# Edge mask as a product on TensorE, high butterfly stages moved from GpSimd to VectorE, squares and absolute values shared with ScalarE

## The chip, the cores and the metric

The program runs on the 8 cores of one Trainium2 chip, each core with its own share of the queries and no traffic between the cores. The metric is the device time in microseconds of the slowest core. Times and profile are read from one profiled execution; the page and the trace are those of its slowest core, core 6.

## The reference

One transformer layer on x of shape 1 x 2048 x 128. Attention has 16 heads of 8 numbers each: an amplitude softplus(x W) divided by its root mean square over the head, and a phase pi * tanh(x W). Queries and keys are amplitude * cos(phase) and amplitude * sin(phase), the score of a pair is the sum of both products, scaled per head, masked causally:

```
scores = (einsum(q_cos, k_cos) + einsum(q_sin, k_sin)) / sqrt(8) * exp(score_log_scale)
attn   = softmax(where(tril, scores, -inf));  out = (attn @ v) @ Wo.T
x = layernorm(x + out);  x = layernorm(x + ffn(x))
```

The feed-forward part is x W_exp + b (128 to 512), nine butterfly stages, a bias, an exact gelu, nine more butterfly stages and W_con (512 to 128). All butterfly stages are linear, so both weight matrices can be multiplied by them ahead of the tokens.

## The kernel before

Each core takes every eighth token as a query (256 queries) and all 2048 keys. Input columns stand as 256 queries and 2048 keys in five **units** of up to 512 columns (`UNITS`, the last has 256). Every engine has one program in order, and semaphores join them; the order is written out by hand.

**Before attention** each unit is projected on TensorE (`amplitudes`, `phases`), goes through softplus (ScalarE Exp and Ln; VectorE `bound` and `softplus`), is squared on VectorE (`square`, L901), summed per head on TensorE, turned into 1/rms on ScalarE (`rms`), spread over the rows by TensorE (`spread`, L395), multiplied in on VectorE (`normalise`, L914 and L915), has its sines made (`absolute_phase` L906 on VectorE, `sines` L672 and L673 on ScalarE), is multiplied (`turn`, L927) and split into a high and a low f16 part (`split_hi` L931, `split_lo` L935). Transfers then place the parts in the tile `kq`: thirty of them from the queue of SP (L352), four with the queries from GpSimd's (`place_queries`, L767). Units 0 to 4 hold key tiles 0 and 1, 2 to 5, 6 to 9, 10 to 13, and 14 and 15. The value projections of units 0 to 3 are made before attention too (`early`, L405; copied by VectorE, L945).

**Attention** is a loop over 42 slots. A slot is one tile of 128 keys and 2 to 8 pairs of heads; key tile kt meets only queries from 16 kt on. For slot n TensorE writes scores into two PSUM banks (`scores`, L489), ScalarE takes one exponential of both (L696), VectorE sets the causal edge, the first 16 query columns of each head, to zero (`mask`, L1079), and TensorE adds the product with the values and a column of ones (`values`, L520), `LAG` slots after the scores. There are two pairs of score banks, so scores(n) wait for exponential n - 2. Slots 8, 24, 34 and 40 are the first that need units 1, 2, 3 and 4.

**Beside the loop** stand the steps of the feed-forward weights. The table `STEPS` says after which slot TensorE does each (`step`); VectorE copies its result out at a slot of its own (`feed_forward_beside`). The weights' four low stages and three middle stages are made as small matrices on GpSimd (`lo_stage`, `mid_stage`, through `fly`, L319 and L322), widened (`widen_lo` L780, `widen_mid` L784) and multiplied in on TensorE (`up_lo`, `up_mid` L426, `down_mid`, `down_lo` L434). The two high stages of each matrix (`hi_stage`, L811 and L813) are elementwise on 512 columns, on GpSimd: those of the down matrix before `down_mid`, those of the up matrix after `up_mid`. VectorE's program in the loop is, per slot, the mask and then what `units_beside` and `feed_forward_beside` name for this slot.

**After attention** (`finish`) the second half of the queries is turned, multiplied with Wo, added and normalised, and both halves go through the hidden layer (L457, L595), gelu on ScalarE (L705, L708), and the output product (`y` L462 and L598).

`keep_warm` issues matmuls on zeros that nothing reads. The program has a second branch for large score scales; the page shows the first one, with one exponential per slot.

## Time and profile before

| | us |
|---|---|
| three timed runs, median | 118.03 (117.67 to 119.21) |
| the profiled execution | 117.08 |
| its span on core 6, the slowest | 115.1 |
| spans of the 8 cores | 112.1 to 115.1 |
| TensorE busy | 88.2 (77% of the span) |
| VectorE busy | 67.3 (58%) |
| ScalarE busy | 58.9 (51%) |
| GpSimd busy | 46.4 (40%) |

The span runs from the first to the last instruction of one core; the execution's time is that of the whole device call and is 2.0 us longer. Matmuls are pipelined and overlap in the records, so TensorE's busy time is no measure of how near it is to its peak. No engine is busy throughout: what matters is which wait ends last in each stretch.

### The profile page before, as it was taken

What the parts mean: (1) busy time and instruction counts of PE and PEld (TensorE: products, weight loads), DVE (VectorE), ACT (ScalarE), POOL (GpSimd) and SP (SyncE); (2) the same over time, 40 slices, a digit from 0 to 9 for tenths busy, and PEclk for the clock granted to TensorE, in tenths of its full rate; (3) what the DMA queues carried; (4) which work ended last, traced back from release to release, by engine and by line L of the source; (5) the groups of instructions that cost most, each with busy time, mean ns of one, the idle gap of its engine ahead of it and who ended that gap; (6) DMA issues with size and microseconds to landing.
All of it is one profiled execution on the core that took longest, in us unless ns stands there. A gap on an engine that the chain in (4) does not pass through costs nothing.

```text
span 115.1 us, 2938 instructions; the slowest of 8 cores (112.1 to 115.1 us)
## 1 busy us (share of the span) xinstructions
PE 88.2 (77%) x990; PEld 49.6 (43%) x992; DVE 67.3 (58%) x144; ACT 58.9 (51%) x85; POOL 46.4 (40%) x84
## 2 busy tenths in 40 slices
PE   3899989779995499579899943999896676449700
PEld 2465421239994113233344412454564455339600
DVE  4226994089981597999887986113474355443320
ACT  0407645986770966367777650535975570032200
POOL 4002318889997889999102993000000002010110
PEclk9999999965799958999999999559999999975595
DMA  1988998720342027033334241000000000000110
GB/s 24 253 207 219 246 173 116 188 70 6 95 115 68 0 52 208 20 85 97 91 77 127 79 110 26 6 0 0 6 0 6 3 6 6 0 0 0 30 25 14
DMA packets 9091, 8.21 MB, mean 71 GB/s; under 512 B 1584, under 2 KB 8112, under 8 KB 9072
## 3 DMA queue, kind: packets, MB, share of 16 engines
q1 hardware_dynamic: 8368, 7.44, 27.4%
q10 hardware_dynamic: 576, 0.27, 1.3%
q0 software_dynamic: 128, 0.26, 0.8%
q8 instruction: 10, 0.16, 0.7%
q14 instruction: 9, 0.07, 0.2%
HBM read 3.12 MB, written 0.13 MB: 28 GB/s over the span
## 4 chain that ended last, share of the span: by engine, by line
PE 30%; DVE 17%; issue 15%; POOL 12%; DMA 11%; ACT 6%; SPq 4%; POOLq 1%; DVEq 1%; ACTq 0%
DMA hi_sb<-hi_coef 9%; PE ps_o L520 7%; PE ps_s L489 6%; ACT prob L696 6%; DVE prob L1079 5%; POOL fly_b L319 4%; POOL fly_a L319 3%; PE ps_m L520 3%; POOL lo_mat L322 3%; DVE parts L931 2%; PE ps_m L434 2%; DVE trig L927 2%; SPq L329 2%; PE ps_m L462 2%; DMA kq<-parts 2%
## 5 line engine op out<-in xcount | busy, mean ns | idle before, releaser
L696 ACT ACTIVATE prob<-ps_s 128x1024 f32<-128x1024 f32 (+10 forms) x42 | 35.2, 862 | 24.4 <-PE ps_s L489 24.3
L1079 DVE SCALAR_TENSOR_TENSOR prob<-prob,keep 128x64 f32<-128x64 f32 (+3 forms) x42 | 17.8, 428 | 21.5 <-ACT prob L696 18.9
L520 PE MATMUL ps_o<-prob,v_ext 128*9 128x256 f32 (+7 forms) x256 | 19.2, 372 | 1.5 <-DVE prob L1079 1.5
L489 PE MATMUL ps_s<-kq 64*128 64x256 f16 (+15 forms) x256 | 16.0, 234 | 4.2 <-DMA kq<-parts 2.6
L865 POOL TENSOR_TENSOR rstd<-lnv,minus_half 128x1 f32<-128x1 f32 x4 | 2.3, 578 | 38.4 <-DVE lnv L984 38.4
L489 PEld LDWEIGHTS ps_s<-kq 64*128 64x128 f16 x256 | 7.0, 96 | 13.2 <-issue 11.1
L401 PE MATMUL ps_s<-zeros 128*128 128x256 bf16 x40 | 6.5, 322 | 1.9 <-DVE zeros L1186 1.9
L520 PEld LDWEIGHTS ps_o<-prob,v_ext 128*9 128x9 f32 x256 | 4.6, 90 | 7.8 <-issue 6.5
L520 PE MATMUL ps_m<-prob,v_ext 128*9 128x128 f32 (+7 forms) x256 | 6.1, 226 | 2.0 <-issue 1.8
L381 PE MATMUL ps_s<-xT_sb,w_sb 128*128 128x512 f32 (+1 forms) x12 | 7.0, 731 | 0.6 <-DMA w_sb<-w_in 0.6
L660 ACT ACTIVATE soft<-soft 128x512 f32<-128x512 f32 (+1 forms) x5 | 2.9, 587 | 7.3 <-DVE soft L889 7.3
L927 DVE TENSOR_TENSOR trig<-trig,amp 128x1024 f32<-128x1024 f32 (+1 forms) x5 | 6.5, 1308 | 0.2 <-DVE amp L915 0.2
L319 POOL TENSOR_TENSOR fly_a<-lo_mat,lo_sb 128x64 f32<-128x64 f32 x8 | 3.8, 479 | 5.2 <-DMA hi_sb<-hi_coef 4.2
L906 DVE SCALAR_TENSOR_TENSOR trig<-trig 128x512 f32<-128x512 f32 (+1 forms) x5 | 3.5, 734 | 4.0 <-ACT trig L667 4.0
L935 DVE TENSOR_TENSOR parts<-trig,parts 128x1024 f16<-128x1024 f32 (+1 forms) x5 | 5.7, 1132 | 0.0
L401 PEld LDWEIGHTS ps_s<-zeros 128*128 128x128 bf16 x40 | 4.4, 113 | 2.9 <-issue 1.8
L889 DVE TENSOR_SCALAR soft<-ps_s 128x512 f32<-128x512 f32 x4 | 2.7, 686 | 4.6 <-PE ps_s L381 4.6
L811 POOL TENSOR_TENSOR hi_a<-up_feat,hi_sb 128x516 f32<-128x516 f32 x2 | 2.5, 1254 | 7.2 <-DVE up_feat L1082 7.0
L319 POOL TENSOR_TENSOR fly_b<-lo_mat,lo_sb 128x64 f32<-128x64 f32 x8 | 5.1, 636 | 0.0
L931 DVE CAST parts<-trig 128x1024 f16<-128x1024 f32 (+1 forms) x5 | 5.0, 994 | 0.1
L520 PEld LDWEIGHTS ps_m<-prob,v_ext 128*9 128x9 f32 x256 | 3.9, 90 | 2.6 <-issue 2.1
L434 PE MATMUL ps_m<-down_feat,lo_wide 128*128 128x128 f32 x8 | 2.8, 454 | 2.7 <-DVE down_feat L1006 2.7
(147 smaller groups left out, 157.7 us busy)
## 6 DMA issues: line engine op xcount, KB each, us to landing
kq<-parts SPq DMA_DIRECT2D x20, 128.0 KB, 2.4
kq<-zeros SPq DMA_DIRECT2D x2, 576.0 KB, 13.5
xT_sb<-xT SPq DMA_DIRECT2D x4, 256.0 KB, 6.0
kq<-parts SPq DMA_DIRECT2D x10, 64.0 KB, 2.0
lo_sb<-lo_coef SPq DMA_DIRECT2D x1, 512.0 KB, 8.5
up_feat<-up_x SPq DMA_DIRECT2D x1, 258.0 KB, 15.0
w_sb<-w_in ACTq DMA_DIRECT2D x2, 128.0 KB, 5.2
down_feat<-down_x SPq DMA_DIRECT2D x1, 256.0 KB, 10.7
```

Source lines behind the costliest of these rows:

```text
L319: ins = eng.tensor_tensor(pairs(t), pairs(y)[:, :, i:i + 1, :].broadcast_to([P, nb * nf // (2 * stride), 2, stride]), w[:, :, first:first ...
L381: ins = pe.matmul(bank[:, a:a + cols.stop - cols.start], w_sb[:, 2 * kind + is_key, :], xT_sb[:, cols], start=True, stop=True)
L401: pe.matmul(bank[:, 0:NQ], zeros[:, 0:P], zeros[:, 0:NQ], start=True, stop=True)
L434: ins = pe.matmul(m[:, i * D:(i + 1) * D], wide[:, 1, i, :], down_feat[:, i, :], start=True, stop=True)
L489: ins = pe.matmul(ps_s[:, 2 * s + j, col:col + w], kq[of, g, NQ + kt * P:NQ + (kt + 1) * P], kq[of, g, EDGE * kt:NQ], start=(i == 0), stop ...
L520: ins = pe.matmul(of_sums, v_ext[:, kt, h, :], prob[:, sl.n % NPROB, at:at + sl.w], start=False, stop=final)
L696: ins = act.activation(prob[:, sl.n % NPROB, 0:2 * sl.span].rearrange("p (b q) -> p b q", b=2), ps_s[:, 2 * s:2 * s + 2, 0:sl.span], ACT.E ...
L906: dve.scalar_tensor_tensor(out=trig[:, 0, c], in0=trig[:, 1, c], scalar=-1.0, in1=trig[:, 1, c], op0=ALU.mult, op1=ALU.max).then_inc(phase ...
L927: dve.tensor_tensor(trig[:, :, c], trig[:, :, c], amp[:, None, c].broadcast_to([P, 2, WIDTH[u]]), ALU.mult).then_inc(turned, 1)
L931: dve.tensor_copy(parts[:, u, 0, :, 0:WIDTH[u]], trig[:, :, UNITS[u]]).then_inc(parts_split, 1)
L935: dve.tensor_tensor(parts[:, u, 1, :, 0:WIDTH[u]], trig[:, :, UNITS[u]], parts[:, u, 0, :, 0:WIDTH[u]], ALU.subtract).then_inc(parts_split, 1)
L1079: dve.scalar_tensor_tensor(out=e, in0=e, scalar=PROB_TOP, in1=keep[:, None, :].broadcast_to([P, 2 * sl.used, EDGE]), op0=ALU.min, op1=ALU. ...
```

## The change

- **Edge mask.** In the branch shown, `mask` leaves VectorE. After the score products of a slot, two more f16 products (one for each half of the rows) add mask_keys times mask_cols to the 16 edge columns of every head. mask_cols is 60000 where row mod 16 is the column, mask_keys is -60000 where the key lies after that query. `values` then waits for the exponential alone. `LAG` goes from 3 to 2. The other branch keeps the old mask.
- **High stages.** `hi_stage` goes from GpSimd to VectorE, unchanged in its operations: four calls, at slots 3 and 9 (down matrix) and 18 and 20 (up matrix).
- **ScalarE** squares units 0 and 1 and takes the absolute value of the phases of units 3 and 4.
- **Loads.** One semaphore each for low, middle and high coefficients in place of one for all three; GpSimd's low stages wait for the low ones alone. One more load, lead_rows (128 x 128 f32, 64 KB), ahead of lead.
- **Order.** `spread` of units 3 and 4 becomes a step of the loop (slots 0 to 2). Value projections of units 1 and 3 move ahead of the spreads on TensorE and ahead of the absolute values on VectorE. normalise(2) goes behind unit 1's split, which now runs in one piece. Warm-up matmuls: 9 in place of 6, then 12, 12 and 24 in place of 20 and 20. In `finish`, hidden(0) and y(0) go ahead of waits for VectorE.

```
-LAG = 3
+LAG = 2
+MASK_UP = 60000.0
-STEPS = ((("value4",), 5, 0), (("up_lo", 0), 7, 1), ...
+STEPS = ((("spread", 3), 0, 0), (("spread", 4), 2, 1), (("value4",), 4, 0), (("up_lo", 0), 7, 1), ...
-V_ORDER = (1, 0, 3, 2)
-WARM = 20
+V_ORDER = (1, 3, 0, 2)
+WARM = 12
+SQUARES_BY_SCALAR, SQUARES_BY_VECTOR = (0, 1), (2, 3, 4)
+ABS_BY_VECTOR, ABS_BY_SCALAR = (0, 1, 2), (3, 4)
...
# SP's queue
+            sp.dma_start(lead_rows_sb[:, :], lead_rows).then_inc(lead_loaded, 16)
             sp.dma_start(lead_sb[:, :], lead).then_inc(lead_loaded, 16)
...
# TensorE, scores(sl, mask_here)
                 if sl.n == 0:
                     pe.wait_ge(pool_placed, 16 * n_pool_places)
                     pe.wait_ge(kq_zeroed, 16 * (XROWS - MAXROW))
-                    pe.wait_ge(normed, 3)
+                    pe.wait_ge(normed, 1)
+                    pe.wait_ge(v_taken, 2)
+                    pe.wait_ge(mask_ready, 1)
...
+                if mask_here:
+                    for j in (0, 1):
+                        of = slice(HALF * j, HALF * (j + 1))
+                        edge = ps_s[:, 2 * s + j, 0:sl.span].rearrange("p (i q) -> p i q", q=w)[:, :, 0:EDGE]
+                        ins = pe.matmul(edge, mask_keys[of, :], mask_cols[of, None, :].broadcast_to([HALF, sl.used, EDGE]), start=False, stop=True)
                 ins.then_inc(scores_ready, 1)
...
-                pe.wait_ge(masked, sl.n + 1)
+                pe.wait_ge(exp_done if mask_here else masked, sl.n + 1)
...
# TensorE, finish
                 ins.then_inc(end_made, 1)
+                step(("hidden", 0), 0)
                 pe.wait_ge(end_taken, 1)
...
-                step(("hidden", 0), 0)
+                step(("y", 0), 0)
                 pe.wait_ge(x1_ready, 2)
                 pe.transpose(ps_s[:, 1, 0:P], x1[:, 1, :], ident[:, :]).then_inc(end_made, 1)
-                step(("y", 0), 0)
                 pe.wait_ge(end_taken, 3)
...
# GpSimd
-                pool.wait_ge(coef_loaded, 16 * 3)
+                pool.wait_ge(lo_loaded, 16)
...
             place_queries()
+            pool.wait_ge(mid_loaded, 16)
...
-            for bit in (1, 0):
-                hi_stage(1, down_feat[:, :, :], bit, down_hi_done)
...
# VectorE, beside the exponentials
                 if n == 0:
                     turn(1)
+                    split_hi(1)
+                    split_lo(1)
+                    normalise(2)
...
+                if n == 3:
+                    dve.wait_ge(hi_loaded, 16)
+                    dve.wait_ge(ffn_loaded, 16 * 2)
+                    hi_stage(1, down_feat[:, :, :], 1, down_hi_done)
                 elif n == 8:
                     take_up("up_lo", 0)
+                elif n == 9:
+                    hi_stage(1, down_feat[:, :, :], 0, down_hi_done)
...
+                elif n == 18:
+                    hi_stage(0, up_feat[:, :, :], 0, up_hi_done)
+                elif n == 20:
+                    hi_stage(0, up_feat[:, :, :], 1, up_hi_done)
...
                 for sl in slots:
-                    mask(sl)
                     if with_units:
                         units_beside(sl.n)
+                    else:
+                        mask(sl)
                     feed_forward_beside(sl.n)
```

## Rows read from the trace of the kernel before

**Rows 1.** Busy time by stretch: from, to, length, then engines, granted clock, DMA.
```profile
37.00:96.50 59.50, 47.62 (x817) 22.89 (x820) 38.62 (x76) 36.44 (x43) 24.25 (x29) 0.91 0.18 48
...
40.00:44.50 4.50, 4.39 (x35) 0.93 (x34) 3.62 (x10) 3.19 (x4) 3.78 (x8) 0.62 0.37 95
...
71.00:78.70 7.70, 7.70 (x70) 3.65 (x70) 1.00 (x4) 3.09 (x4) 0.00 (x0) 0.56 0.01 2
```

**Rows 2.** Chain that ended last, to the first scores: start us, us, what.
```profile
5.79 10.90 DMA hi_sb<-hi_coef
...
32.93 0.75 POOL kq L767
33.69 1.05 POOL kq L767 x2
34.74 1.91 DMA kq<-parts
36.64 0.35 issue
36.99 0.41 PE ps_s L489 x4
```

**Rows 3.** Timeline of TensorE in the loop: start us, us, operation, idle before.
```profile
48.48 0.37 PE L489 MATMUL ps_s<-kq 64*128 64x224 f16 x4 [1.30 <-DMA kq<-parts]
...
58.33 0.54 PE L520 MATMUL ps_o<-prob,v_ext 128*9 128x208 f32 x8
58.80 0.49 PE L426 MATMUL ps_m<-up_feat,mid_wide 128*128 128x129 f32 x2
59.22 0.34 PE L489 MATMUL ps_s<-kq 64*128 64x192 f16 x4
59.49 0.54 PE L520 MATMUL ps_o<-prob,v_ext 128*9 128x208 f32 x8
...
70.97 0.46 PE L434 MATMUL ps_m<-down_feat,lo_wide 128*128 128x128 f32 x2 [2.68 <-DVE down_feat L1006]
...
92.64 0.36 PE L489 MATMUL ps_s<-kq 64*128 64x16 f16 x16
92.93 1.25 PE L520 MATMUL ps_m<-prob,v_ext 128*9 128x64 f32 x86
95.95 0.54 PE L520 MATMUL ps_m<-prob,v_ext 128*9 128x32 f32 x42 [1.78 <-issue]
```

**Rows 4.** Who waited for whom: us in total, times, longest us.
```profile
PE ps_o L520 <- DVE prob L1079: 1.5, 3, 0.8
...
PE ps_m L449 <- DVE attnT L1025: 1.1, 1, 1.1
...
PE ps_m L445 <- DVE attn L1014: 0.9, 1, 0.9
...
PE ps_m L426 <- DVE v_ext L945: 0.6, 1, 0.6
```

**Rows 5.** Timeline of VectorE, same columns as rows 3.
```profile
16.68 0.68 DVE L901 TENSOR_TENSOR soft<-amp 128x512 f32<-128x512 f32 x1
...
28.53 1.34 DVE L935 TENSOR_TENSOR parts<-trig,parts 128x1024 f16<-128x1024 f32 x1
...
38.80 1.21 DVE L927 TENSOR_TENSOR trig<-trig,amp 128x1024 f32<-128x1024 f32 x1
...
67.58 1.16 DVE L1129 TENSOR_TENSOR out_bias_sb<-out_bias_sb 128x128 f32<-128x128 f32 x1
```

**Rows 6.** Groups of instructions of the page: busy, mean ns, idle before.
```profile
L1079 DVE SCALAR_TENSOR_TENSOR prob<-prob,keep 128x64 f32<-128x64 f32 (+3 forms) x42 | 17.8, 428 | 21.5 <-ACT prob L696 18.9
...
L489 PE MATMUL ps_s<-kq 64*128 64x256 f16 (+15 forms) x256 | 16.0, 234 | 4.2 <-DMA kq<-parts 2.6
```

**Rows 7.** Timeline of TensorE after the loop.
```profile
102.82 0.45 PE L591 MATMUL ps_s<-ident,x 128*128 128x128 f32 x1 [1.63 <-DVE x L990]
103.22 2.05 PE L462 MATMUL ps_m<-down_feat,hidT 128*128 128x128 f32 x8
105.06 1.92 PE L595 MATMUL ps_s<-x1T,up_w 128*128 128x128 f32 x8
```

**Rows 8.** Timeline of VectorE after the loop, first row of x1T's second half.
```profile
103.37 0.29 DVE L1042 COPY x1T<-ps_s 128x128 f32<-128x128 f32 x1 [0.70 <-PE ps_s L591]
```

More of the change, by code:

```diff
@@ L131, in pieces @@
     def pieces(s):
-        return PIECES.get(s[0], 1)
+        return 1 if s == ("spread", NU - 1) else PIECES.get(s[0], 1)
     after = {n: [] for n in range(last + LAG + 1)}
@@ L415, in step @@
                 m = fill(s) if i == 0 else ps_m[:, misc[s][0], :]
-                if k == "value4":
+                if k == "spread":
+                    n = WIDTH[s[1]] // pieces(s)
+                    ins = spread(m, s[1], n * i, n * (i + 1))
+                elif k == "value4":
                     ins = make_value(m, NU - 1, i)
@@ L549, in attention @@
                     if n <= last:
-                        scores(slots[n])
+                        scores(slots[n], with_units)
                     if n >= LAG:
-                        values(slots[n - LAG])
+                        values(slots[n - LAG], with_units)
                     for s, i in after[n]:
-                        if with_units or s[0] != "value4":
+                        if with_units or s[0] not in ("spread", "value4"):
                             step(s, i)
@@ L642, in _ @@
                 early()
-                for i in range(pieces(("value4",))):
-                    step(("value4",), i)
+                for early_step in (("spread", 3), ("spread", 4), ("value4",)):
+                    for i in range(pieces(early_step)):
+                        step(early_step, i)
                 row_maxima()
@@ L725, in _ @@
             tanh(4)
-            for u in range(2, NU):
-                sines(u)
+            absolute_phase(3)
+            sines(2)
+            sines(3)
+            absolute_phase(4)
+            sines(4)
             act.wait_ge(flag_ready, 1)
@@ L855, in _ @@
                 pool.wait_ge(max_stored, 16 * NMAX * QT * 2)
-            for i in (0, 1):
-                b, k = misc["up_mid", i]
-                pool.wait_ge(misc_free[b], k + 1)
-            for bit in (0, 1):
-                hi_stage(0, up_feat[:, :, :], bit, up_hi_done)
             for i, t in enumerate(NORMS):
@@ L949, in values, with hi_stage, pairs @@
                     free(("value4",), ins)
+            def hi_stage(d, x, bit, done):
+                n = x.shape[2]
+                o_step, i_step = 2 - d, 1 + d
+                def pairs(t):
+                    return t.rearrange("p (h l) f -> p h l f", l=2)
+                shape = [P, 2, 2, n]
+                ta = hi_a[:, 0:HB * n].rearrange("p (b f) -> p b f", b=HB)
+                tb = hi_b[:, 0:HB * n].rearrange("p (b f) -> p b f", b=HB)
+                for i, t in ((0, ta), (1, tb)):
+                    first = i_step * i
+                    w = hi_sb[:, d, bit, :, first:first + o_step + 1:o_step]
+                    if bit == 0:
+                        own, w = pairs(x)[:, :, i:i + 1, :], w[:, :, :, None]
+                    else:
+                        own, w = pairs(x)[:, i:i + 1, :, :], w.rearrange("p l o -> p o l")[:, :, :, None]
+                    ins = dve.tensor_tensor(pairs(t), own.broadcast_to(shape), w.broadcast_to(shape), ALU.mult)
+                link(ins)
+                dve.tensor_tensor(x, ta, tb, ALU.add).then_inc(done, 1)
+                dve.wait_ge(done, 1 + (bit == (1, 0)[d]))
             def row_maxima():
@@ L1198, in _ @@
             softplus(1)
-            square(0)
             bound(3)
-            square(1)
             softplus(2)
             square(2)
+            bound(4)
             softplus(3)
-            bound(4)
             square(3)
@@ L1210, in _ @@
             edges()
+            normalise(0)
+            for u in (1, 3):
+                values(u)
             absolute_phase(0)
             absolute_phase(1)
-            normalise(0)
             turn(0)
```

181 lines of the change are left out of this document (86 added, 95 removed).

## The prediction

> **What bounds the kernel now.** I read the stretches first. The attention loop, from the first scores to the last product with the values, takes 59.5 us, half the time, and TensorE is busy in most of it at a mean granted clock of 0.91; in two stretches the clock is near its lower level (1.2 GHz): 0.62 in 40.0 to 44.5 and 0.56 in 71.0 to 78.7 [rows 1]. TensorE's timeline shows why it is the engine to follow. In an undisturbed slot with a feed-forward step its values, step and scores follow one another without a gap, and the same point comes back after 59.49 - 58.33 = 1.16 us [rows 3]. A slot without a step would cost it about 0.74, less than ScalarE's exponential. The other rows of that view are gaps: 1.30 us for the placing of unit 1, 2.68 for VectorE's copy of down_feat, and a hole of 1.78 inside one run of products, with no releaser, which no VectorE work explains [rows 3]. The list of waits adds 1.5, 1.1, 0.9 and 0.6 us in which TensorE stood behind VectorE [rows 4]. VectorE is late because its program is in order: each slot's mask waits for that slot's exponential (18.9 us of waiting over 42 masks [rows 6]) and whatever stands behind the mask waits too.
>
> The loop starts late for another reason. The chain of waits goes from the load of hi_sb, which GpSimd's first low stage waits for with the other coefficients though it needs none of them, through GpSimd's stages to its placing of the queries at 32.93, their landing at 36.64 and the first scores at 36.99 [rows 2].
>
> **The change, part by part.**
>
> *Start of the loop.* GpSimd may start once lo_sb is in. It was issued first of the three coefficients and no row of the chain holds its landing; I take about 4 us off the 16.7 us at which the chain leaves hi_sb. The queries' placing is then bound by split_lo(0), which ends on VectorE at 28.53 + 1.34 = 29.87 [rows 5]: the second pair of GpSimd's transfers takes 1.05, the landing 1.91 and the release 0.35 [rows 2], so 33.2. Three sets of transfers of unit 0 on SP's queue come in just behind, issued at the pace of before, and give some 35.0. split_lo(0) itself hardly moves: ScalarE takes two squares (VectorE 0.68 each, [rows 5]) and the sums come some 0.4 us earlier, but VectorE now copies two value banks ahead of the absolute values, and that eats it. The absolute values of units 3 and 4 and the sines behind them still end before the first exponential. The three tiny mask operands and the 64 KB load ahead of them fall into VectorE's idle time before tanh. Gain 2.0 us; ends 0 and 3.7.
>
> *Masks off VectorE.* 42 masks of 428 ns, 17.8 us busy [rows 6], go, and with them the coupling to the exponentials. Unit 1 no longer starts behind mask 0 at 38.80 [rows 5] but some 5 us earlier, so the 1.30 us wait for its placing goes. So do the waits of rows 4, 4.1 us, which are all masks or work queued behind masks (attn and attnT, the copy of value4). The copy of down_feat stood behind masks and behind a 128x128 add that took 1.16 us while GpSimd's hi_stage ran [rows 5]; without either, the 2.68 us go too. Sum 8.1 us.
>
> *The clock after the stall.* After those 2.68 us of idleness the granted clock is 0.56 for 7.7 us, with TensorE busy all the time [rows 1]. Priced with pitches of full-clock slots (scores and values shrink with the query count, 0.42 for the step's two products, 59.22 - 58.80 [rows 3]), the same four slots would take about 4.8 us. Gain 2.9. The low clock at 40.0 to 44.5 came after the thin start of the loop; it stays, I suppose.
>
> *The mask product.* 84 more f16 products of 64 rows and 32 to 128 columns, each with its weights. The nearest row is sixteen products of 64x16 with weights in 92.93 - 92.64 = 0.29 us, 18 ns each [rows 3]: 84 of them are 1.5 us, and nearly all on the path, as the loop is bound by TensorE. The other end is the mean record of a score product, 234 ns [rows 6], if nothing overlapped: 19.7 us. I take 18 ns and say 1.6, since the next thing TensorE does is the same kind of work. The Trainium skill, TensorE: Matmul & The Clock Gate, "Wait — 56ns, not 53.3ns?", puts the floor from start to start near 25 ns however few the columns; by it the term would be 2.1 us, and this trace's 18 ns lie below that floor. The spread of unit 4 now stands in slot 2, and costs 0.4 us there; those of unit 3 are hidden by the first exponentials.
>
> *High stages on VectorE.* Two multiplications and an addition of 512 columns, 0.68 us each as for the square [rows 5], with two internal waits about 2.3 us a call, 9.1 in all, against 17.8 of masks. They are hidden where VectorE has no due time, but the two of the up matrix (4.6 us) stand ahead of the copy of down_mid. up_mid ends at slot 17, down_mid at slot 22: five slots of 1.16 are 5.8 us [rows 3], so 1.2 us of cover is left. If it is gone, down_lo waits and the low clock comes back. VectorE also waits at slot 3 for up_x, long landed, and at slot 5 for value4 with unit 2's split behind it; slot 24 needs that 18 slots later. Cost 0.
>
> *The end.* y(0) stood between the turn of x1's second half and hidden(1): hidden(1) began at 105.06, while its input was copied at 103.37 + 0.29 [rows 7, 8]. It will begin at about 103.8, as y(0) fits into the 1.63 us wait before [rows 7] and the one before it. hidden(0) moves into a wait for VectorE as well. Gain 1.3. The hole of 1.78 [rows 3] stays. Shorter LAG saves nothing: the same products follow the last exponential.
>
> **Sum.** 2.0 + 8.1 + 2.9 + 1.3 - 1.6 - 0.4 = 12.3 off. Where this many waits go at once, others that they hid appear; I put back 1.3 us, as much as the largest single wait for a transfer now [rows 3], which leaves 11.0: 106.1 against the profiled execution's 117.08. The median of the runs is 0.95 higher, which makes 107.0; I take **106.5**, between the two. About 2% is what a measurement of this kernel can tell from no change: 115.7 and 120.4 are the bounds.
>
> **The rivals.**
>
> *The stall moves into VectorE's new work* (chance 0.16). The 1.2 us of cover ahead of the down_mid copy are not there, because VectorE reached up_mid's copy late behind the splits of units 3 and 4. For it: one queue, in order, with 9 us more in it. Against: all else on it got earlier. Price: 2.7 us of waiting and 2.9 of low clock: 112.
>
> *The start gains nothing* (0.10). GpSimd's stages, begun four us earlier, now run beside VectorE's softplus and squares and slow each other, as the 1.16 us add beside GpSimd shows [rows 5]; then unit 1 is late at slot 8 too. 2.0 + 1.3 back: 109.8. The Trainium skill, SBUF — State Buffer, "SBUF: two separate sides", has VectorE operations with two SBUF inputs and GpSimd operations take one pair of ports in turns, each for a whole instruction; by it every square and softplus sum would push a GpSimd stage back, and the time is this rival's. The slow add agrees with that.
>
> *Nothing comes back* (0.09). No new waits (1.3), and the low clock at the start goes as well, 4.5 us at 0.62 [rows 1] being worth some 2: 103.2.
>
> *The mask product does not overlap* (0.04). The edge columns are a third accumulation into banks just written, in strided rows; if each product waits for the one before it to drain, 234 ns [rows 6] times 84 adds 18.1 us to 106.5: 124.6, slower. It is slower than before from about 155 ns a product on. Against it: the values' accumulating products show no such gap [rows 3].
>
> The forecast itself has 0.61; its own range is 104 to 110. The range over all cases, 8 in 10, is 103 to 112.5. Faster by over 2%: all but the mask rival and the bad tails of the first two, 0.93; within 2%: 0.04; slower: 0.03.
>
> **What the profile after would show.** First scores near 35.0, and no wait for hi_sb in the chain. No wait of L520 for VectorE. Slots with a step at about 1.2 us, and records of L489 in pairs at the end of each slot with no gap behind them. down_lo without a wait of more than 0.5 us, and a granted clock above 0.9 from slot 8 to 37. The whole loop in 50 to 52 us. hidden(1) within 0.5 us of x1T's copy. The prediction is wrong if ScalarE's wait for scores is still above some 15 us, if TensorE waits for VectorE's down_feat, or if the pitch of a slot with a step is above 1.4 us.

## The result, and the profile after

The changed kernel takes **109.15 us** (median; 107.36 to 110.42), the kernel before 118.45 on the same chip: a ratio of 0.9095, with a 95% interval of 0.8968 to 0.9221. The forecast was 106.5 in a range of 103.0 to 112.5. The profiled execution took 107.36 with a span of 105.8, against 117.08 and 115.1 before; the forecast made against that execution was 106.1.

In some executions one die, or both, has a lower granted clock and takes longer: the medians hold them and the ratio leaves them out, which is why it is below 109.15 / 118.45 = 0.921.

The first view is the page of the slowest core, core 3: busy time with the number of instructions, the granted clock in 40 slices, and four of the costliest groups.

```profile
PE 88.6 (84%) x1089; PEld 50.3 (48%) x1089; DVE 56.0 (53%) x112; ACT 60.5 (57%) x89; POOL 28.7 (27%) x72
...
PEclk9999999999999555559999999999999997599655
...
L728 ACT ACTIVATE prob<-ps_s 128x1024 f32<-128x1024 f32 (+10 forms) x42 | 35.3, 861 | 16.3 <-PE ps_s L510 16.1
L504 PE MATMUL ps_s<-kq 64*128 64x256 f16 (+15 forms) x256 | 16.3, 234 | 3.4 <-DMA kq<-parts 3.4
L540 PE MATMUL ps_o<-prob,v_ext 128*9 128x256 f32 (+7 forms) x256 | 18.6, 364 | 0.0
...
L510 PE MATMUL ps_s<-mask_cols,mask_keys 64*128 64x32 f16 (+3 forms) x84 | 8.2, 191 | 0.0
L540 PE MATMUL ps_m<-prob,v_ext 128*9 128x128 f32 (+7 forms) x256 | 6.4, 227 | 1.9 <-issue 1.9
```

The products with the values (L540) have 0.0 us of idle time ahead of them in ps_o and the mask products (L510) have none: TensorE no longer waits for a mask. In the loop, the two low stretches of before [rows 1] are one now, five slices right at its start; both kernels have low slices again behind the loop. The spans of the cores say how much hangs on it:

```profile
core 1: 99.6 us, clock 0.970
...
core 3: 105.8 us, clock 0.887
...
core 5: 105.5 us, clock 0.898
```

The cores spread over 6.2 us, where the eight of before lie between 112.1 and 115.1. To see where, I cut each core's timeline at four points that both kernels have: the first scores, the first scores with 224 columns (slot 8), the first with 64 (slot 38), and the last product with the values. The numbers are us; a mean is over the eight cores of one execution.

| | first scores at | slots 0 to 8 | 8 to 38 | 38 to last values | from there to the end | span |
|---|---|---|---|---|---|---|
| before, core 6 (slowest) | 36.99 | 11.49 | 40.40 | 7.61 | 18.6 | 115.1 |
| after, core 3 (slowest) | 35.38 | 14.92 | 32.07 | 6.55 | 16.9 | 105.8 |
| after, core 1 (fastest) | 35.23 | 9.58 | 33.10 | 6.24 | 15.4 | 99.6 |
| before, mean | 36.35 | 10.59 | 42.29 | 7.29 | 17.6 | 114.1 |
| after, mean | 35.59 | 11.72 | 32.59 | 6.55 | 16.6 | 103.0 |

Slots 8 to 38 give 8.3 us on the slowest core and 9.7 in the mean; slots 0 to 8 take back 3.4 and 1.1. This is how the loop starts, in TensorE's timeline (start, length, engine, line, operation, tiles, shape, count, idle time before and its releaser), first on core 3, then on core 1:

```profile
29.21 2.78 PE L411 MATMUL ps_s<-zeros 128*128 128x256 bf16 x24
35.38 0.61 PE L504 MATMUL ps_s<-kq 64*128 64x256 f16 x4 [3.38 <-DMA kq<-parts]
...
31.35 3.15 PE L411 MATMUL ps_s<-zeros 128*128 128x256 bf16 x24
35.23 0.40 PE L504 MATMUL ps_s<-kq 64*128 64x256 f16 x4 [0.73 <-DMA kq<-parts]
```

and the windows 36 to 48 of the same two cores (busy time and count of each engine, then granted clock, DMA share and GB/s):

```profile
36.00:48.00 12.00, 12.00 (x75) 4.24 (x74) 5.80 (x8) 6.04 (x6) 5.93 (x15) 0.51 0.25 67
...
36.00:48.00 12.00, 12.00 (x150) 5.36 (x148) 10.38 (x13) 9.37 (x11) 7.37 (x13) 1.00 0.28 72
```

Both cores reach their first scores within 0.15 us of each other. On core 3 the 24 warm-keeping products end 3.38 us before the scores; TensorE then issues 75 products in 12 us at a granted clock of 0.51, nearly its lower level of 1.2 GHz. On core 1 the gap is 0.73 and it issues 150 at 1.00 (2.4 GHz). The end of the cold stretch is seen in the same run of values, again on core 3:

```profile
43.03 1.04 PE L540 MATMUL ps_o<-prob,v_ext 128*9 128x256 f32 x8
44.01 0.58 PE L504 MATMUL ps_s<-kq 64*128 64x240 f16 x4
...
48.51 0.59 PE L540 MATMUL ps_o<-prob,v_ext 128*9 128x240 f32 x8
```

Over the 32 cores in the profiles of the four kernels that share this start (the change, its repetition c0, e4 and e7) there is no exception: the 10 with a gap of at most 0.83 us took 9.58 in slots 0 to 8, the 22 with a gap of 1.89 or more took 12.5 to 15.0.

But something else parts the same cores. These are the windows 26 to 31, before the loop, of core 1 and then of core 3:

```profile
26.00:31.00 5.00, 3.66 (x23) 3.36 (x24) 4.81 (x6) 4.95 (x11) 1.59 (x3) 0.77 0.13 34
...
26.00:31.00 5.00, 4.64 (x41) 4.20 (x42) 4.90 (x5) 3.88 (x9) 3.79 (x4) 1.00 0.10 27
```

Core 1 had just been at the low clock. So had all 10 cores with the short gap (0.71 to 0.86 in this window), and none of the 22 others (1.00). The low clock stretches the products ahead of the loop, so the warm-keeping ends later and the gap is short. These 32 cores can't tell whether the short gap or the earlier low stretch kept the clock up in the loop; e1 bears on that.

The mask product costs next to nothing. A slot with a step (L439 is `up_mid`), still core 3:

```profile
60.00 0.34 PE L504 MATMUL ps_s<-kq 64*128 64x192 f16 x4
60.17 0.18 PE L510 MATMUL ps_s<-mask_cols,mask_keys 64*128 64x32 f16 x2
60.28 0.54 PE L540 MATMUL ps_o<-prob,v_ext 128*9 128x208 f32 x8
60.75 0.49 PE L439 MATMUL ps_m<-up_feat,mid_wide 128*128 128x129 f32 x2
61.17 0.34 PE L504 MATMUL ps_s<-kq 64*128 64x192 f16 x4
```

From the scores to the values it is 60.28 - 60.00 = 0.28 us with the pair of mask products, 59.49 - 59.22 = 0.27 before without it [rows 3]. The period is 61.17 - 60.00 = 1.17, against 1.16.

The tail, again core 3, TensorE and then the VectorE copy that releases L612:

```profile
85.63 1.06 PE L540 MATMUL ps_m<-prob,v_ext 128*9 128x48 f32 x82
88.62 0.29 PE L540 MATMUL ps_m<-prob,v_ext 128*9 128x16 f32 x14 [1.93 <-issue]
...
97.46 1.13 PE L612 MATMUL ps_s<-x1T,up_w 128*128 128x128 f32 x8 [0.54 <-DVE x1T L1078]
...
97.02 0.29 DVE L1078 COPY x1T<-ps_s 128x128 f32<-128x128 f32 x1 [0.55 <-PE ps_s L609]
```

hidden(1) starts 97.46 - 97.31 = 0.15 us after the copy of its input, 105.06 - 103.66 = 1.40 before [rows 7, 8]. The hole with no releaser inside the last run of values is still there.

### The profile page after: what moved, and what is told of

Same layout as the page of the kernel before. It is cut to its first block, busy times and chain, and to the rows that moved or that the text cites. A ratio compares the mean times of both kernels' runs of the same rounds, so it can differ in the third digit from the quotient of the medians.

```text
span 105.8 us, 3057 instructions; the slowest of 8 cores (99.6 to 105.8 us)
## 1 busy us (share of the span) xinstructions
PE 88.6 (84%) x1089; PEld 50.3 (48%) x1089; DVE 56.0 (53%) x112; ACT 60.5 (57%) x89; POOL 28.7 (27%) x72
## 4 chain that ended last, share of the span: by engine, by line
PE 68%; DMA 9%; DVE 8%; issue 6%; SPq 4%; ACT 1%; POOLq 1%; POOL 1%; DVEq 0%; ACTq 0%
PE ps_o L540 16%; PE ps_s L504 13%; DMA xT_sb<-xT 6%; PE ps_m L540 5%; PE ps_m L405 3%; PE ps_s L398 3%; PE ps_m L439 3%; PE ps_m L447 3%; PE ps_s L388 3%; SPq L359 3%; DMA kq<-parts 2%; PE ps_o L388 2%; DVE trig L941 2%; PE ps_o L615 2%; PE ps_m L388 2%
## 5 line engine op out<-in xcount | busy, mean ns | idle before, releaser
L728 ACT ACTIVATE prob<-ps_s 128x1024 f32<-128x1024 f32 (+10 forms) x42 | 35.3, 861 | 16.3 <-PE ps_s L510 16.1
L540 PE MATMUL ps_o<-prob,v_ext 128*9 128x256 f32 (+7 forms) x256 | 18.6, 364 | 0.0
L504 PEld LDWEIGHTS ps_s<-kq 64*128 64x128 f16 x256 | 6.6, 95 | 13.2 <-issue 10.6
L411 PE MATMUL ps_s<-zeros 128*128 128x256 bf16 x71 | 11.2, 320 | 1.9 <-DVE zeros L1227 1.9
L411 PEld LDWEIGHTS ps_s<-zeros 128*128 128x128 bf16 x71 | 7.7, 112 | 4.3 <-issue 2.6
L510 PE MATMUL ps_s<-mask_cols,mask_keys 64*128 64x32 f16 (+3 forms) x84 | 8.2, 191 | 0.0
L540 PE MATMUL ps_m<-prob,v_ext 128*9 128x128 f32 (+7 forms) x256 | 6.4, 227 | 1.9 <-issue 1.9
L540 PEld LDWEIGHTS ps_o<-prob,v_ext 128*9 128x9 f32 x256 | 4.4, 89 | 4.0 <-issue 1.5
L388 PE MATMUL ps_s<-xT_sb,w_sb 128*128 128x512 f32 (+1 forms) x12 | 5.9, 594 | 0.4 <-DMA xT_sb<-xT 0.4
L405 PE MATMUL ps_m<-rinv,to_head 32*128 32x256 f32 (+1 forms) x10 | 5.2, 675 | 0.1
L540 PEld LDWEIGHTS ps_m<-prob,v_ext 128*9 128x9 f32 x256 | 3.9, 90 | 2.9 <-issue 2.3
L704 ACT ACTIVATE trig<-trig,half_pi 128x512 f32<-128x512 f32 (+1 forms) x5 | 3.4, 673 | 3.4 <-DVE trig L913 3.3
L925 DVE SCALAR_TENSOR_TENSOR amp<-ps_m,amp 128x512 f32<-128x512 f32 (+1 forms) x4 | 2.5, 619 | 4.5 <-PE ps_m L405 4.5
L510 PEld LDWEIGHTS ps_s<-mask_cols,mask_keys 64*128 64x128 f16 x84 | 4.5, 102 | 0.3
L737 ACT ACTIVATE hidT<-ps_m,up_bias_sb 128x128 f32<-128x128 f32 x4 | 1.1, 369 | 5.4 <-PE ps_m L470 5.4
L945 DVE CAST parts<-trig 128x1024 f16<-128x1024 f32 (+1 forms) x5 | 3.9, 775 | 0.5
```

The source lines that it names most:

```text
L388: ins = pe.matmul(bank[:, a:a + cols.stop - cols.start], w_sb[:, 2 * kind + is_key, :], xT_sb[:, cols], start=True, stop=True)
L405: return pe.matmul(bank[:, a:b], to_head[of, :], rinv[of, g, a:b], start=True, stop=True)
L411: pe.matmul(bank[:, 0:NQ], zeros[:, 0:P], zeros[:, 0:NQ], start=True, stop=True)
L504: ins = pe.matmul(ps_s[:, 2 * s + j, col:col + w], kq[of, g, NQ + kt * P:NQ + (kt + 1) * P], kq[of, g, EDGE * kt:NQ], start=(i == 0), stop ...
L510: ins = pe.matmul(edge, mask_keys[of, :], mask_cols[of, None, :].broadcast_to([HALF, sl.used, EDGE]), start=False, stop=True)
L540: ins = pe.matmul(of_sums, v_ext[:, kt, h, :], prob[:, sl.n % NPROB, at:at + sl.w], start=False, stop=final)
```

## The experiments

Medians stand beside a run of the kernel before on the same chip: 118.54 for c0 to e3, 118.06 for e4 to e7, 120.6 for b1 and e8 to e10, 117.88 there by the measure of the ratio. "Mean" is the mean over cores of the one profiled execution, cut as in the table above; for the change and its repetition c0, the same kernel, it is 103.0 and 104.2, so a difference of about 1 us between two such means shows nothing.

**c0, the change again**, for the chip of e1 to e3. 

> The changed kernel itself, beside which the three others of this chip are read. In its first profile four cores went through slots 1 to 6 at the low clock after TensorE had stood 2.1 to 3.4 us before the first scores, and the other four stood under 0.9 us and kept the high clock. Theory A (the idle time ahead of the first scores decides the clock of the loop's start) expects the same split, with the cores of the longer gap again 3 to 5 us longer from first scores to last values. Theory B (the clock falls by chance) expects no link between gap and clock. Ratio 0.90 to 0.92.

Measured: 108.45 (107.57 to 111.28). Two cores with a gap of 0.8 took 9.58 in slots 0 to 8, six with 1.9 to 3.1 took 14.0. In the change it was four and four. So which core starts cold changes from one execution to the next, and the time of the slowest core hardly does.

**e1, the last warm-keeping products later.**

```
-                keep_warm(2 * WARM, ps_s[:, 0, :])
+                pe.wait_ge(parts_split, split_count(0, 1))
+                keep_warm(2 * WARM + 8, ps_s[:, 0, :])
```

> The last warm-up run waits for the low part of unit 0 (split_lo(0)) and has 32 products in place of 24, so that TensorE stands at most about 1 us before the first scores on every core. Theory A (idle time there costs the clock): no core at the low clock in slots 1 to 6, loop of the slowest core about 4 us shorter, ratio about 0.03 under the changed kernel's, 0.87 to 0.89. Theory B (the low clock comes from the thin work in slots 0 to 2 themselves): as many cores as before at the low clock, ratio within 0.01 of the changed kernel's.

The last warm-keeping run waits for unit 0's low part and has 32 products in place of 24; which of the two helps was not separated.

Measured: **105.05** (103.22 to 105.95), 3.4 us below c0 on the same chip and the fastest version of all. Its start and its tail on core 0, in TensorE's timeline:

```profile
32.23 3.65 PE L411 MATMUL ps_s<-zeros 128*128 128x256 bf16 x32 [1.11 <-DVE parts L950]
36.66 0.39 PE L504 MATMUL ps_s<-kq 64*128 64x256 f16 x4 [0.78 <-DMA kq<-parts]
...
82.62 1.01 PE L540 MATMUL ps_m<-prob,v_ext 128*9 128x48 f32 x74
85.34 0.32 PE L540 MATMUL ps_m<-prob,v_ext 128*9 128x16 f32 x22 [1.71 <-issue]
```

Every core has a gap under 0.9 us. The mean falls by 2.4 us, from 104.2 to 101.9: slots 0 to 8 give 2.2 (10.69, against 12.89 in c0), the stretch from 38 to the last values 0.6, what follows 0.2; slots 8 to 38 take back 0.4 and the later first scores 0.2. But only five cores took 9.6; three took 12.5 with gaps of 0.71, 0.72 and 0.77, no longer than those of the warm ones (they ran the first 2.2 to 2.4 us of the loop at full clock and only then slowed). "No core at the low clock" was expected, so theory A holds in part only. What e1 adds is seven cores with a short gap and no low stretch in 26 to 31: four of them kept the clock, where none of the 22 with the long gap did. So the gap counts, and a short one is not enough. That the thin work of slots 0 to 2 takes part, as theory B has it, is not excluded; I can't say from these runs what else decides. The hole has moved: 74 products before it and 22 behind, where it was 82 and 14. Eight more products ahead of the loop have moved it forward by exactly eight.

**e2, everything but the mask product**: the mask is a VectorE multiplication again.

```
-                        scores(slots[n], with_units)
+                        scores(slots[n], False)
...
+                    mask(sl)
```

> Only the mask goes back: no mask products, VectorE masks each slot's exponentials first, the rest as changed. Theory A (the gain in the loop is the uncoupling of VectorE from the exponentials): TensorE again waits for masks and for work behind them, 4 to 8 us in all, against 1.6 us of mask products saved; 3 to 7 us slower than the changed kernel, ratio 0.94 to 0.97. Rival (the gain is from taking the high stages off GpSimd, which slowed VectorE): masks at 0.22 us each disturb little, within 1.5 us of the changed kernel, ratio 0.90 to 0.93.

Measured: 118.73 (118.36 to 119.81), a ratio of 1.0192 [1.0019, 1.0365] to the kernel before: the whole gain is gone, 10 us over c0 where 3 to 7 were expected. The waits of core 5, the slowest (total, times, longest):

```profile
ACT prob L728 <- PE ps_s L504: 27.3, 30, 3.5
DVE prob L1117 <- ACT prob L728: 22.7, 21, 4.7
...
PE ps_o L540 <- DVE prob L1117: 6.4, 5, 2.1
```

The three waits that [rows 4, 6] show are back: ScalarE for the scores, VectorE for the exponential, TensorE for the mask. Slots 8 to 38 take 41.6 in the mean, slots 0 to 8 14.6. The rest of the change alone is even 2.3 us slower than before in the mean of the cores (116.4 to 114.1); slots 0 to 8, which all eight cores began cold, lost 4.0. TensorE's wait for the mask is 6.4 us here and was 1.5 before. This kernel has LAG 2, one slot less than before between a mask and the values that need it; what that adds was not run.

**b1, the reverse: the kernel before with the mask product only.** The operands and their load are made as in the change; LAG, WARM, the order of the steps, the high stages, squares, absolute values and the end are as before.

```
+                        ins = pe.matmul(edge, mask_keys[of, :], mask_cols[of, None, :].broadcast_to([HALF, sl.used, EDGE]), start=False, stop=True)
...
-                pe.wait_ge(masked, sl.n + 1)
+                pe.wait_ge(exp_done if mask_here else masked, sl.n + 1)
```

> The kernel before with one part of the change: the mask as a product, with its three operands and the one load; LAG 3, high stages on GpSimd, everything else as before. The kernel with only the high stages back on GpSimd took 32.07 us from slot 8 to slot 38 on all cores. Theory (the mask product alone is the loop's gain): 32 to 34 us here, against 40.2 to 44.7 before, and a run of 108 to 111. Rival (the new order of VectorE's work and the shorter lag are needed for it): 36 us or more, run above 113.

Measured: 110.85 (108.09 to 115.36), beside 120.6 on this chip; by the measure of the ratio, 108.09 and 109.66 beside 117.88. The profile has spans of 102.5 to 106.1. Mean: 104.4, so the mask product alone gives 9.7 us, where the whole change gave 11.1 in its first profile and 9.9 in c0. Slots 8 to 38 take 32.17 on all eight cores, 42.29 before. Its gaps are mostly short (0.7 to 1.6 on six cores), with 20 warm-keeping products on either side of the last value projection, as before, and slots 0 to 8 take 9.8. The gap decides nothing alone here either: a core with 0.71 us fell to the low clock and one with 1.15 did not, and those with 2.77 and 2.98 took 11.1 and 10.0, at most 2.3 us more than the best with 8.76. Its first scores come at 37.2 and what follows the last values takes 20.05. Its hole, on core 2, lies behind the last values, in warm-keeping products:

```profile
85.37 0.28 PE L406 MATMUL ps_s<-zeros 128*128 128x256 bf16 x1
87.36 0.72 PE L406 MATMUL ps_s<-zeros 128*128 128x256 bf16 x5 [1.70 <-issue]
```

**e3, each mask product twice** (the second adds the same again, so the masked scores fall twice as far).

```
-                    for j in (0, 1):
+                    for rep, j in ((0, 0), (0, 1), (1, 0), (1, 1)):
```

> The mask products are issued twice, 84 more products with their weights, each adding the same again. If one costs what the sum took (18 ns), 1.5 us more than the changed kernel; if it costs what the start-to-start of the profile after says, about 0.11 us for a pair (55 ns each), 4.6 us more, less where ScalarE bounds the slot; if they waited for each other, 19 us more. I expect 2 to 4.6 us, ratio 0.02 to 0.04 above the changed kernel's.

Measured: 106.86 (106.02 to 108.12). The same slot as above, on its slowest core:

```profile
59.67 0.34 PE L504 MATMUL ps_s<-kq 64*128 64x192 f16 x4
59.84 0.20 PE L510 MATMUL ps_s<-mask_cols,mask_keys 64*128 64x32 f16 x4
59.98 0.54 PE L540 MATMUL ps_o<-prob,v_ext 128*9 128x208 f32 x8
...
86.65 1.08 PE L540 MATMUL ps_m<-prob,v_ext 128*9 128x48 f32 x96 [0.52 <-issue]
```

0.31 us from scores to values, against 0.28. Slots 8 to 38 go from 32.07 to 32.83, that is 0.76 us for the 60 more products of 30 slots, 13 ns each. So the second pair costs 25 ns where the first cost some 10. The single starts, which the rows above merge, show why "13 ns each" is only a mean: the four products start at 59.845, 59.848, 59.873 and 59.876. The two of a pair work on the two halves of the rows and start 3 ns apart; the next pair comes 28 ns later. The values' weights come 171 ns behind the last score product before (59.315 to 59.486), 104 behind the last mask product in the change (60.176 to 60.280) and 102 in e3: the first pair falls mostly into that gap.

2 to 4.6 us more than the change was expected; the run is 1.6 below c0. That this kernel with more work is faster has two places: the hole now lies ahead of the last 96 products and is 0.52 to 1.07 us long there instead of 1.65 to 2.19 (38 to last values 5.45 in the mean, 6.54 in c0), and what follows takes 16.2 instead of 17.0, at a mean granted clock of 0.79 instead of 0.74.

**e4, the high stages back on GpSimd.** All four calls leave VectorE's slots 3, 9, 18 and 20 and stand in GpSimd's program, where they stood before; the two of the down matrix:

```
-                    hi_stage(1, down_feat[:, :, :], 1, down_hi_done)
...
-                    hi_stage(1, down_feat[:, :, :], 0, down_hi_done)
...
+            for bit in (1, 0):
+                hi_stage(1, down_feat[:, :, :], bit, down_hi_done)
```

> Only the high stages go back to GpSimd; the mask stays a product. Read from slot 8 to slot 38, where the changed kernel takes 32.1 to 33.1 us on every core and the kernel before 40.2 to 44.7. Theory A (the masks' tie to the exponentials made VectorE late, GpSimd's stages cost little by themselves): 32 to 34.5 us, the whole run within 1.5 us of the changed kernel. Rival (the shared slow-down of VectorE and GpSimd is half of the gain): 36 us or more, run at least 3 us longer than the changed kernel.

Measured: 108.85 (107.67 to 109.86), not to be told from c0's 108.45. Slots 8 to 38 take 32.07 on all eight cores, on the two that started warm as well. In the change the warm cores need 33.1 there, and this is why (the list for core 1 of the change holds just these two after the start):

```profile
57.50 0.46 PE L447 MATMUL ps_m<-down_feat,mid_wide 128*128 128x128 f32 x2 [0.29 <-DVE up_feat L1120]
63.44 0.46 PE L447 MATMUL ps_m<-down_feat,lo_wide 128*128 128x128 f32 x2 [0.66 <-DVE down_feat L1042]
```

With the high stages on VectorE, down_mid and down_lo wait for its copies by 0.95 us in all; a core that started cold is too late to notice. VectorE itself in the change, core 1, alone and beside GpSimd:

```profile
41.55 1.22 DVE L982 TENSOR_TENSOR hi_a<-down_feat,hi_sb 128x512 f32<-128x512 f32 x1 [0.24 <-DVE trig L941]
42.70 1.54 DVE L982 TENSOR_TENSOR hi_b<-down_feat,hi_sb 128x512 f32<-128x512 f32 x1
...
49.59 0.69 DVE L982 TENSOR_TENSOR hi_a<-down_feat,hi_sb 128x512 f32<-128x512 f32 x1
...
40.37 3.32 POOL L821 TENSOR_TENSOR mid_wide<-mid_mat,in 128x512 f32<-128x512 f32 x2
```

The same multiplication takes 0.69 us alone and 1.22 and 1.54 while GpSimd's two multiplications run. Each of VectorE's two ends 0.55 us behind one of GpSimd's: at 42.77 and 44.24, where GpSimd's end at 42.22 and 43.69. The Trainium skill, SBUF — State Buffer, "SBUF: two separate sides", has such a VectorE operation and a GpSimd operation that reads SBUF exclude each other for a whole instruction; the trace agrees with that, as 0.69 us of work ahead of each of VectorE's ends would begin within 0.14 us of the end of GpSimd's.

**e5, LAG 3 instead of 2.**

```
-LAG = 2
+LAG = 3
```

> LAG 3 in place of 2 in the changed kernel. My sum gave the shorter lag nothing: slot 8 to 38 within 0.3 us of 32.1 to 33.1, the stretch from slot 38 to the end within 0.5 us of 6.2 to 6.8, run within 1 us of the changed kernel. Rival (the third slot of lag keeps TensorE's start thin and costs clock): slots 0 to 8 at the low clock on more cores, 1 to 3 us longer.

Measured: 107.49 (106.94 to 108.7), a ratio of 0.9138 [0.8954, 0.9323], the change's within its interval. Slots 8 to 38 take 32.17; slots 0 to 8 12.0 to 13.5, as one slot's values leave that stretch. LAG is worth nothing measurable either way. All eight cores started cold, with gaps of 1.8 to 3.4.

**e6, GpSimd waits for all three coefficients again** before its first low stage.

```
+                pool.wait_ge(mid_loaded, 16)
+                pool.wait_ge(hi_loaded, 16)
```

> GpSimd's low stages wait again for all three coefficients. If the start of the loop gains from the earlier low stages, the first scores move from 35.0 to 36.2 back to about 36 to 37.5, some 1.2 us later, and TensorE idles longer ahead of them, so that nearly all cores are at the low clock up to slot 8 (12.5 to 14 us for slots 0 to 8): run 1 to 3 us above the changed kernel. Rival (SP's transfers bound the start, GpSimd is not late): first scores within 0.4 us of the changed kernel's.

Measured: 110.33 (109.76 to 110.44), ratio 0.9334 [0.9195, 0.9473]. First scores at 36.31 in the mean (35.59 in the change), the gap before them 2.9 to 4.7, and slots 0 to 8 14.1. The separate semaphores move the start by 0.7 us. The longer gap leaves no core warm, and this is dearer than the later start: in the mean, slots 0 to 8 lose 1.3 us to c0 and 2.4 to the change.

**e7, the end in the order of before**: hidden(0) behind the second half's output product, y(0) ahead of hidden(1).

```
-                step(("hidden", 0), 0)
...
-                step(("y", 0), 0)
...
+                step(("hidden", 0), 0)
...
+                step(("y", 0), 0)
```

> hidden(0) and y(0) stand again where they stood in the kernel before; all else as changed. The stretch from the last product with the values to the end of the span was 18.6 us on the slowest core before and 16.9 after; the sum gave 1.3 us to this order. Theory A: 18.0 to 18.6 us, run 1 to 1.7 us longer. Rival (TensorE at the low clock at the end sets it whatever the order): within 0.4 us of 16.9.

Measured: 110.23 (108.57 to 113.52), ratio 0.9253 [0.905, 0.9457]; from the last values to the end 18.1 in the mean, 16.6 in the change and 17.0 in c0. The order is worth 1.1 to 1.5 us there. The stretch varies by itself: with the new order it is also 17.0 in e4 and 17.3 in e5, and the ratio's interval overlaps that of the change.

**e8, all squares and absolute values on VectorE.**

```
-SQUARES_BY_SCALAR, SQUARES_BY_VECTOR = (0, 1), (2, 3, 4)
-ABS_BY_VECTOR, ABS_BY_SCALAR = (0, 1, 2), (3, 4)
+SQUARES_BY_SCALAR, SQUARES_BY_VECTOR = (), (0, 1, 2, 3, 4)
+ABS_BY_VECTOR, ABS_BY_SCALAR = (0, 1, 2, 3, 4), ()
```

> The changed kernel with all squares and absolute values on VectorE again. The prediction gave this part nothing. If that holds, first scores stay between 35.0 and 36.2 and the run within 1 us of the changed kernel. Rival (it hurts, since VectorE has the two value copies ahead of the absolute values): first scores 0.5 to 1.5 us later and TensorE idle for longer ahead of them, run 0.5 to 2 us longer.

Measured: 112.91, with executions from 107.78 to 114.98. In the profile the granted clock of cores 0 and 1 is 0.81 from slot 8 to slot 38, where the other six have 1.00, and the stretch takes them 36.6 us instead of 32.07. The other six have first scores at 35.5 to 36.4 and 12.5 to 15.2 in slots 0 to 8, against 35.0 to 35.9 and, on cold cores, 14.0 in c0. Sharing the squares may give some 0.4 us of start; whether it does stays open. Cores 0 and 1 have the hole ahead of the last 14 products as the others do, 1.62 and 1.34 us long: a granted clock of 0.81 by itself doesn't remove it.

**e9, 74 products of 16 columns more ahead of the loop**, to move the hole: 37 at the head of early(), 37 behind the second batch of warm-keeping products.

```
+            def small(n):
+                for _ in range(n):
+                    pe.matmul(ps_s[:, 0, 0:16], zeros[:, 0:P], zeros[:, 0:16], start=True, stop=True)
...
+                small(37)
```

> The changed kernel with 74 more products of 16 columns that nobody reads, 37 in TensorE's wait for the first columns of x and 37 in its wait for tanh(2), both ahead of the loop. Theory C (the hole of 1.9 us in the last values sits at a fixed place of TensorE's instruction stream): the hole moves forward by 74 products, from 14 before the end to about 88, where values(39) wait for the exponential anyway, and shrinks to 0.5 to 1 us as in the kernel with two mask products; slot 38 to the end in 5.2 to 5.7 us against 6.2 to 6.8, and less low clock after it; run 1 to 2 us shorter. Rival (the hole belongs to the place in the work): it stays 14 products before the end.

Measured: 112.44 (112.32 to 112.69), slower than the change, where 1 to 2 us less were expected. All eight cores of the profile are at a granted clock of 0.77 to 0.80 over their span, so only its shape can be read. Window 48 to 92 and the last run of values on core 3:

```profile
48.00:92.00 44.00, 44.00 (x831) 23.98 (x832) 20.50 (x36) 30.46 (x38) 0.57 (x1) 0.81 0.18 47
...
90.90 1.15 PE L545 MATMUL ps_m<-prob,v_ext 128*9 128x48 f32 x96
```

TensorE is busy for all of the 44 us, at 0.81 instead of 1.00, and slots 8 to 38 take 36.6, the same as on cores 0 and 1 of e8. The 96 products run without a hole; of the eight cores only two have one, of 0.26 and 0.37 us, ahead of the last 86. So moving the instructions shrinks or removes it, which the same granted clock did not do in e8: from 38 to the last values takes 4.9, against 6.6, although the clock is lower. At full clock something is left of it, as e10 shows.

**e10, e1, e4 and e9 together**, edited as there.

> Mask product as changed, high stages on GpSimd, the warm-up run behind split_lo(0) with 32 products, and the 74 small products. If the three gains add: slots 0 to 8 in 9.6 us on most cores, slot 8 to 38 in 32.07 on all, slot 38 to the end in 5.2 to 5.7, run of 101.5 to 104, under the 105.05 of the kernel with the later warm-up alone. Rival (the low clock only moves to another place): 105 or more.

Measured: 113.15 (112.72 to 114.34), far above the 101.5 to 104 expected. Six of eight cores are at a granted clock of 0.78 to 0.80. One of the other two, core 5, shows what the three edits do at full clock:

```profile
83.55 1.07 PE L545 MATMUL ps_m<-prob,v_ext 128*9 128x48 f32 x95 [0.60 <-issue]
```

Its first scores come at 37.83, its loop takes 46.8 us and its span is 100.4; the best core of the change has 35.23, 48.9 and 99.6. The other, core 4, has a gap of 2.58 in spite of e1's edit and takes 13.97 in slots 0 to 8. The small products delay the start, by 2 us on core 5 and by 1.4 in the mean of e9. Most cores were at the low 0.8 in all nine executions of the two kernels with small products, while b1 and e8 on the same chip had executions without it. These runs don't tell why: the extra products may cause it, or the chip's state at that time. Whether the three gains add is open.

## Why the forecast was right, and where its steps were not

**Masks and waits (8.1) and the clock behind the stall (2.9).** Right in kind and nearly in size. Of the 11.0 us, 8.6 belong to slots 8 to 38: the wait for unit 1 (1.3) ends at slot 8, and the one for attnT (1.1) lies behind slot 38. There the slowest core gained 8.3 us, the mean 9.7. b1 and e2 show from both sides that the mask product makes this gain: slots 8 to 38 take 32.2 us with it alone and 41.6 with all but it. The clock is 1.00 from slot 8 to the hole.

**Mask product (+1.6).** Mis-sized: 0.01 us per slot, 0.4 in all, where 84 times 18 ns were put down. It goes into the gap ahead of the values' weights. e3 shows that a pair costs 25 ns once the gap is full. The Trainium skill, TensorE: Matmul & The Clock Gate, "Wait — 56ns, not 53.3ns?", has no two products start less than about 25 ns apart. The forecast held a mean of 18 ns against it, which is a misreading: those sixteen products too start in pairs, 1 to 3 ns apart, with 25 ns from pair to pair (92.704, 92.729, 92.754, 92.780). On each half of the rows the trace agrees with the Trainium skill's figure; two products on different halves start closer. The rival in which each product waits for the one before (124.6) is out.

**The clock at the start, "it stays, I suppose".** This is the step that failed, and the largest error. It was 0.62 over 4.5 us before [rows 1] and is 0.51 over 12 us on the slowest core. By the forecast's own terms slots 0 to 8 should take 11.5 - 1.3 (the wait for unit 1) + 0.4 (the spread) = 10.6 us there; they took 14.9, 4.3 more. The sum never asked when TensorE's work ahead of the loop ends. There are not fewer warm-keeping products in its last run (24 for 20), but the change moves two value projections forward and two spreads into the loop, so that this run ends at 31.9 to 34.9, against 35.6 to 36.7 before, and the first scores come only 0.8 earlier in the mean. This leaves TensorE idle for 1.9 to 3.4 us on ten of the 16 cores of the change and its repetition; before, it was 1.3 at most. A cold core took 5.3 us longer than a warm one in the worst case (14.9 to 9.6), 1 us of which is given back because a late core meets no wait for VectorE. e1 got 2.2 us of it back in the mean. That the sum came within 1.3 us of its execution is luck: what was put back for "other waits" (1.3) and saved on the mask product (1.2) had nothing to do with the error that they covered.

**The start (-2.0).** 36.99 to 35.38 from slowest core to slowest, 1.6; but 0.8 in the mean, and e6 puts the semaphores at 0.7. "split_lo(0) hardly moves" did not hold: it ended at 30.0 in the mean of the cores before and ends at 30.9 now, so what stands ahead of it and beside it cost more than the squares gave. GpSimd's work beside it is one part. On core 1 its two absolute values, 1.44 before, take 2.95 while GpSimd widens its matrices:

```profile
23.89 2.95 DVE L913 SCALAR_TENSOR_TENSOR trig<-trig 128x512 f32<-128x512 f32 x2
...
23.78 2.52 POOL L817 TENSOR_TENSOR lo_wide<-lo_mat,over 128x512 f32<-128x512 f32 x2
```

That is the mechanism of the rival "the start gains nothing", at part of its price. The chain of waits now runs as forecast, without hi_sb, through VectorE's split and SP's five issues of unit 0:

```profile
27.69 1.37 DVE parts L945
...
31.70 0.54 SPq L359
...
32.27 2.44 DMA kq<-parts
34.71 0.67 issue
35.38 0.61 PE ps_s L504 x4
```

The landing takes 2.44 us on this path, 1.91 on GpSimd's in the forecast.

**High stages (0).** Right on the slowest core, by luck: the 1.2 us of cover hold only because that core is late. On warm cores they are short by 0.95 us, as e4 shows by taking the stages away. It is the first rival in small, without its loss of clock.

**Spread (+0.4).** Not measured by itself. Warm cores take 9.58 in slots 0 to 8, b1's best 8.76; the difference of 0.8 holds both spreads and LAG.

**The end (-1.3) and the hole.** The order gave 1.1 to 1.5 (e7). The hole stays, as said, and follows the place in TensorE's instruction stream, not a tile: eight products more ahead, and it comes eight products earlier. The traces say more if all of TensorE's records are counted from their start, products, weight loads and what its sequencer does. The hole then stands behind 1977 to 1980 records before and in e2 (on six of its cores), and behind 2233 to 2236 in every other kernel, wherever it is there, whatever instructions these are; three cores of b1 and one of the change have both. The two places are 256 records apart, within two. Its length depends on the tiny products just before it, but not on their number alone: 82 gave 1.65 to 2.19 us (the change and c0), 74 gave 1.16 to 1.71 (e1), 10 gave 0.26 to 0.37 or none (e9), but e3 has 0.52 to 1.07 with none of its last run before it. This looks like the delivery of instructions falling behind products that start 13 ns apart in the mean. The Trainium skill, Runtime: NRT & Kernel Launch, "Instruction fetch mechanics", has instructions brought in by blocks of 256 while the engine runs, mostly hidden. The distance of 256 agrees with it; that the cost is mostly hidden does not hold here, where up to 2.2 us are not. That it is this fetch is argued from that distance, and no run shows the fetch itself.

**The views named beforehand.** First scores at 35.4 on the slowest core (35.0 forecast), no hi_sb in the chain, no wait of the values for VectorE, slots of 1.17 us, mask pairs without idle time behind them and hidden(1) 0.15 us behind its copy: as said or close to it. The loop is 53.5 us on the slowest core and 50.9 in the mean, 50 to 52 being forecast. down_lo waits for 0.66 us on core 1. ScalarE's wait for scores is 16.1 us on the slowest core, above the 15 that should have proved the forecast wrong; on core 1 it is 12.0, so the cold start crossed the mark: the forecast's own sign of its being wrong was there, in the stretch whose clock it had not worked out. TensorE's wait for VectorE's down_feat, another such sign, is there too on the warm cores (0.66 us).

## What to carry over

When a change takes an engine's waits away, look at what it does to TensorE in the few microseconds before its long stage: here an idle stretch of 2 to 3 us ahead of the loop went with 3 to 5 us more inside it, a third to a half of what the whole change gained, and shortening it brought part of that back. Mean and slowest core then part company, so read all eight cores. An elementwise mask that each step waits for can go into the matmul that makes the scores for almost nothing, if it falls into a gap, as here the one ahead of the values' weights; all that came with it was worth 1.3 us in the mean by the change's first profile and 0.1 by its second.

## What the runs showed of the hardware

- Two products on the two halves of the rows, 32 columns each and with their own weights, start 3 ns apart, and the next pair 28 ns later (e3). A second pair adds 25 ns to a slot, the first about 10.
- With a gap of 1.89 us or more ahead of the loop, 22 of 22 cores with the change's start lost the full clock. With one of at most 0.83 us 10 of 10 kept it, all of them just out of a low stretch; in e1, of seven cores with a gap of 0.71 to 0.88 and no such stretch, four did.
- A dense run of tiny products met a stall of mostly 0.5 to 2.2 us behind about 1980 or 2236 of TensorE's records, two places 256 records apart, in all the kernels. What stands there decides whether it costs 2 us or nothing (e9).
- A two-input VectorE operation of 512 columns takes 0.69 us alone, 1.22 to 1.54 beside GpSimd (the change, core 1).
